# First weight product over the first weights, bias rows on VectorE, projection weights scaled by ScalarE and transposed by DMAs, second x ahead of the scan weights

## What was changed

The product of the three weights (w123) moves over the first feed-forward weights, so the second fold can run among the last scan products. The projection weights come untransposed, are scaled by ScalarE in eight pieces by a scalar per row, and are transposed by eight DMAs. The bias is split by VectorE. Three of the second quarter's four x tiles are loaded ahead of the first scan weights. The third residual x lies over the scan weights. w3 is loaded in quarters, each over a pair of w2 blocks that is used up. VectorE's tree steps are cut into a multiply and an add that wait for their own operands alone, and all engines' orders are written anew.

```diff
-        w123 = nc.alloc_sbuf_tensor_at("w123", [128, 8, D], BF16, offset=ws_base).ap()
+        w123 = nc.alloc_sbuf_tensor_at("w123", [128, 8, D], BF16, offset=xs_base + 2 * 16384).ap()
+        wpn = nc.alloc_sbuf_tensor_at("wpn", [128, 8, 512], F32, offset=xs_base).ap()
+        wstage = nc.alloc_sbuf_tensor_at("wstage", [128, 8, 1024], BF16, offset=xs_base).ap()
+        xthird = nc.alloc_sbuf_tensor_at("xthird", [128, 4, D], F32, offset=ws_base).ap()
...
# SyncE
+            def load_second(q):
+                if q == 0:
+                    e.wait_ge(xn_ready, 12)
+                elif q == 1:
+                    e.wait_ge(wp_turned, 128)
+                else:
+                    wait_full(e, "m", 3, 1, 1)
...
+            def turn_wp(i):
+                e.wait_ge(wp_scaled, i + 1)
+                if i == 0:
+                    e.wait_ge(turned, 16)
+                e.dma_start_transpose(out=wpb[:, :, 128 * i:128 * (i + 1)],
+                                      in_=scaled(i)).then_inc(wp_turned, 16)
...
+            load_wp()
+            load_second(0)
+            for i in range(8):
+                turn_wp(i)
             load_second(1)
             load_second(2)
...
# GpSimd
-            for i in range(4):
-                e.dma_start(out=ws[:, i], in_=ws_d[i]).then_inc(ws_in[i], 16)
-            for jt in range(4):
-                e.dma_start(out=xs[:, SLOT1[1], jt, :],
-                            in_=x_v[1, :, jt // 2, jt % 2, :]).then_inc(x_in[1][jt], 16)
+            for jt in (0, 1, 2):
+                load_first(1, jt)
+            load_ws(0)
+            load_first(1, 3)
+            for i in (1, 3, 2):
+                load_ws(i)
             load_w1(0)
             load_w1(1)
             load_w2(0)
             load_first(2)
             load_w2(1)
-            load_w2(2)
             load_first(3)
             load_w2(3)
-            split_bias()
...
+            load_w3(0)
+            load_w2(2)
+            for i in (1, 2, 3):
+                load_w3(i)
...
# TensorE
             scan_in(0, 0, 1)
+            turn(1, 0)
+            turn(1, 1)
             scan_in(0, 1, 0)
             scan_in(0, 1, 1)
...
             scan_in(2, 1, 1)
+            turn(3, 3)
+            fold2(0)
+            fold2(1)
+            scan_in(3, 0, 0)
+            fold2(2)
+            scan_in(3, 0, 1)
+            fold2(3)
+            scan_in(3, 1, 0)
+            proj(0, 0)
+            scan_in(3, 1, 1)
+            proj(0, 1)
+            fold2(4)
...
# ScalarE
+            def scale_wp(i):
...
+                e.activation(scaled(i), wpn[:, i, :], AF.Copy,
+                             scale=scalec[:, i:i + 1]).then_inc(wp_scaled, 1)
...
# VectorE
-                e.wait_ge(v_step, steps[0])
...
+            def up_mul(q, l):
+
+                if l == 1:
+                    e.wait_ge(normed, 2 * q + 2)
+                    e.wait_ge(scan_done, q)
+                else:
+                    e.wait_ge(v_step, done["up", q, l - 1])
+                done["mul", q, l] = multiply(*tree(q, l))
+
+            def up_add(q, l):
+                dst, _, _, t = operands(*tree(q, l))
+                e.wait_ge(v_step, done["mul", q, l])
+                done["up", q, l] = step(e.tensor_tensor(dst, dst, t, OP.add))
...
-                ins = e.tensor_tensor(wpb[:, i, :], wpx[:, i, :], scaleb, OP.mult)
...
             stats_in(0, 0, 1)
+            split_bias(0)
             stats_in(0, 1, 2)
...
+            stats_in(1, 0, 2)
+            split_bias(4)
+            stats_out(1, 0, 2)
             residual_factors(0)
-            stats_in(1, 0, 2)
+            stats_in(1, 2, 4)
             norm_add(0, 0)
```

More of the change, by code:

```diff
@@ L235, in sync_program @@
             load_second(1)
             load_second(2)
[L237 to L244, removed]
+            for jt in range(4):
+                turn(0, jt)
+            turn(1, 0)
+            store(0, 0)
+            turn(1, 1)
+            turn(1, 2)
+            store(0, 1)
+            turn(1, 3)
+            store(0, 2)
+            turn(2, 0)
+            store(0, 3)
@@ L245, in sync_program @@
+            store(1, 0)
+            turn(2, 1)
+            store(1, 1)
+            turn(2, 2)
+            store(1, 2)
+            turn(2, 3)
+            store(1, 3)
+            for jt in range(4):
+                store(2, jt)
+            for jt in range(4):
+                turn(3, jt)
+            for jt in range(4):
+                store(3, jt)
             for q in range(NQ):
@@ L259, in load_w2, with load_w3, load_first @@
                 e.dma_start(out=w2[:, 2 * i:2 * i + 2], in_=w2_d[:, 2 * i:2 * i + 2]).then_inc(w2_in[i], 16)
-            def load_first(q):
+            def load_w3(i):
+                wait_full(e, "f1", 2 * i + 1)
+                e.dma_start(out=w3[:, 2 * i:2 * i + 2, :],
+                            in_=w3_d[:, 2 * i:2 * i + 2, :]).then_inc(w3_in[i], 16)
+            def load_first(q, *jt):
+                if q == 1:
+                    e.dma_start(out=xs[:, SLOT1[q], jt[0], :],
+                                in_=x_v[q, :, jt[0] // 2, jt[0] % 2, :]).then_inc(x_in[q][jt[0]], 16)
+                    return
                 if q == 2:
-                    for jt in range(4):
-                        e.wait_ge(xn0_ready[jt], 1)
+                    for k in range(4):
+                        e.wait_ge(xn0_ready[k], 1)
                 else:
@@ L296, in pool_program @@
             load_w2(1)
-            load_w2(2)
             load_first(3)
             load_w2(3)
-            split_bias()
[L301 to L315, removed]
+            load_w3(0)
+            load_w2(2)
+            for i in (1, 2, 3):
+                load_w3(i)
+            for n in range(6):
+                rstd2(n)
+            load_last()
+            for n in range(6, 16):
+                rstd2(n)
         def tensor_program(e):
@@ L376, in fold2 @@
                 if cb == 0:
-                    e.wait_ge(w3_in[0], 16)
-                    e.wait_ge(w3_in[1], 16)
+                    for i in range(4):
+                        e.wait_ge(w3_in[i], 16)
                     for eb in range(8):
@@ L424, in tensor_program @@
             e.wait_ge(id_in, 16)
-            for jt in range(0, 4):
+            for jt in range(4):
                 turn(0, jt)
@@ L428, in tensor_program @@
             scan_in(0, 0, 1)
+            turn(1, 0)
+            turn(1, 1)
             scan_in(0, 1, 0)
             scan_in(0, 1, 1)
-            for jt in range(0, 4):
-                turn(1, jt)
+            turn(1, 2)
+            turn(1, 3)
+            scan_in(1, 0, 0)
+            scan_in(1, 0, 1)
             fold1(0)
-            scan_in(1, 0, 0)
+            scan_in(1, 1, 0)
             fold1(1)
-            scan_in(1, 0, 1)
+            scan_in(1, 1, 1)
             fold1(2)
-            scan_in(1, 1, 0)
+            fold1(3)
@@ L439, in tensor_program @@
             turn(2, 0)
-            scan_in(1, 1, 1)
+            fold1(4)
             turn(2, 1)
-            for eb in (3, 4, 5):
-                fold1(eb)
+            fold1(5)
             turn(2, 2)
+            fold1(6)
             turn(2, 3)
-            fold1(6)
             fold1(7)
             scan_in(2, 0, 0)
+            turn(3, 0)
             scan_in(2, 0, 1)
+            turn(3, 1)
             scan_in(2, 1, 0)
-            turn(3, 0)
+            turn(3, 2)
             scan_in(2, 1, 1)
-            for jt in (1, 2, 3):
-                turn(3, jt)
@@ new lines, in tensor_program @@
+            scan_in(3, 0, 0)
[7 more added lines that the diff above has]
+            fold2(4)
+            proj(0, 2)
+            fold2(5)
+            proj(0, 3)
+            fold2(6)
+            proj(1, 0)
+            fold2(7)
+            proj(1, 1)
+            ffn(0, 0)
+            proj(1, 2)
+            ffn(0, 1)
+            proj(1, 3)
+            ffn(0, 2)
@@ L493, in tensor_program @@
+            proj(2, 0)
+            ffn(0, 3)
+            proj(2, 1)
+            ffn(1, 0)
+            proj(2, 2)
+            ffn(1, 1)
+            proj(2, 3)
+            ffn(1, 2)
+            ffn(1, 3)
+            for jt in (0, 1, 2):
+                ffn(2, jt)
+            proj(3, 0)
+            ffn(2, 3)
+            for jt in (1, 2, 3):
+                proj(3, jt)
+            for jt in range(4):
                 ffn(3, jt)
@@ L640, in scalar_program @@
                 turned_out(0, jt)
+            rstd(1, 0, 2)
+            apply1(1, 0)
             m_out(0, 0, 0)
+            apply1(1, 1)
             m_out(0, 0, 1)
+            turned_out(1, 0)
+            rstd(1, 2, 4)
+            turned_out(1, 1)
+            inverse(0, 0)
+            apply1(1, 2)
             m_out(0, 1, 0)
-            rstd(1, 0, 2)
-            inverse(0, 0)
+            apply1(1, 3)
             m_out(0, 1, 1)
-            rstd(1, 2, 4)
-            apply1(1, 0)
-            apply1(1, 1)
@@ L650, in scalar_program @@
```

(302 more changed lines are left out.)

322 lines of the change are left out of this document (142 added, 180 removed), and 25 rows, old and new, of the table order.

## The computation

```python
# per core: x (2048, 1024); k = 256
x = layernorm(x)                      # mean and variance over the row
xn = x * rsqrt(mean(x*x) + 1.19e-7)
M = (xn @ W_m.T).reshape(T, 256, 2, 2)
M = M / max(frobenius_norm(M), 1e-6)
S[t] = M[t] @ M[t-1] @ ... @ M[0]     # a scan of 2x2 matrices, 256 of them side by side
h = (S @ v).reshape(T, 512)
x1 = input + x + out_scale * (h @ W_proj.T)
y = x1 + tanh(((layernorm(x1) @ W) @ A1) @ A2 + bias)
```

## The kernel as it stood

| what | value |
|---|---|
| median of three runs | 282.14 us |
| the profiled execution, its span on the slowest core | 283.41 us, 281.9 us |
| TensorE busy in the span | 221.9 us (79%) |
| VectorE busy | 207.9 us (74%) |
| ScalarE busy | 168.6 us (60%) |
| GpSimd busy | 42.3 us (15%) |
| VectorE in the nine stretches of 20 us from 40 to 220 us | 19.20, 18.61, 17.93, 17.99, 18.50, 19.38, 16.16, 19.27, 18.03 us |
| ScalarE in the five stretches of 20 us from 40 to 140 us | 10.24, 9.59, 19.27, 18.46, 11.63 us |
| TensorE's granted clock, 40 to 60 us and 60 to 80 us | 0.57, 1.00 |

### Its profile

The page is one execution under the profiler, slowest core; times in us unless marked ns, Lnnn a source line. Parts: engine busy times, 40 slices in busy tenths (PEclk is TensorE's granted clock), DMA queues, the critical chain, the costliest instruction groups (busy, mean ns, idle before and its releaser), DMA issues.

```text
span 281.9 us, 3608 instructions; the slowest of 8 cores (271.4 to 281.9 us)
## 1 busy us (share of the span) xinstructions
PE 221.9 (79%) x1056; PEld 102.1 (36%) x1056; DVE 207.9 (74%) x329; ACT 168.6 (60%) x241; POOL 42.3 (15%) x64
## 2 busy tenths in 40 slices
PE   0059922499997789926999999999896799997980
PEld 0043402244453334413444444444342244443430
DVE  0660569999888999889999888899998269653221
ACT  2182557614499998993574447686586135878420
POOL 1370000592000010000000011123331103112000
PEclk9999995589999999975999999999999599999996
DMA  5899999999600008997300079512309940298397
GB/s 67 244 136 177 221 163 172 227 256 255 180 1 0 0 1 226 237 177 195 139 0 2 0 214 295 165 38 42 70 3 300 355 88 1 41 221 211 80 305 266
DMA packets 25850, 40.66 MB, mean 144 GB/s; under 512 B 17891, under 2 KB 17891, under 8 KB 25190
## 3 DMA queue, kind: packets, MB, share of 16 engines
q1 hardware_dynamic: 21648, 23.60, 30.8%
q0 software_dynamic: 3888, 16.78, 28.7%
q10 hardware_dynamic: 294, 0.05, 0.1%
HBM read 36.22 MB, written 8.39 MB: 158 GB/s over the span
## 4 chain that ended last, share of the span: by engine, by line
DVE 30%; PE 27%; DMA 18%; issue 14%; ACT 4%; POOL 2%; SPq 1%; DVEq 1%; ACTq 0%; POOLq 0%
DMA xs<-x 12%; PE ps L383 10%; PE ps L418 8%; DVE tmp L850 6%; DMA xnT<-xn 6%; PE ps L348 6%; DVE ab L848 3%; PE ps L398 3%; DVE P L848 2%; DVE tmp L895 2%; DVE sq L819 2%; DVE P L854 2%; DVE tmp L911 2%; DVE ab L854 1%; ACT bt L622 1%
## 5 line engine op out<-in xcount | busy, mean ns | idle before, releaser
L418 PE MATMUL ps<-w,xnT 128*128 128x512 bf16 x256 | 60.4, 391 | 6.1 <-DMA xnT<-xn 6.1
L348 PE MATMUL ps<-xnT,ws 128*128 128x512 bf16 x256 | 59.5, 393 | 4.8 <-ACT xnT L540 4.8
L334 PE MATMUL ps<-ident_sb,xn 128*128 128x128 bf16 x128 | 13.6, 271 | 35.5 <-ACT xn L520 34.9
L418 PEld LDWEIGHTS ps<-w,xnT 128*128 128x128 bf16 x256 | 25.5, 100 | 38.8 <-issue 10.6
L348 PEld LDWEIGHTS ps<-xnT,ws 128*128 128x128 bf16 x256 | 25.5, 101 | 37.0 <-issue 9.8
L369 PE MATMUL ps<-w,w 128*128 128x512 bf16 x128 | 30.2, 394 | 4.2 <-DMA w<-w_ffn 2.2
L398 PE MATMUL ps<-wpb,hT 128*128 128x512 bf16 x128 | 29.9, 379 | 0.0
L383 PE MATMUL ps<-w,w 128*128 128x512 bf16 x128 | 28.3, 379 | 0.0
L552 ACT ACTIVATE ab<-ps 128x1024 f32<-128x1024 f32 x16 | 16.3, 1021 | 19.8 <-PE ps L348 12.5
L622 ACT ACTIVATE bt<-ps 128x1024 f32<-128x1024 f32 x16 | 16.3, 1016 | 19.4 <-PE ps L418 19.4
L311 POOL TENSOR_SCALAR ve<-ss 128x1 f32<-128x1 f32 x16 | 6.4, 403 | 133.5 <-ACT xn L594 133.5
(11 more groups left out here) (78 smaller groups left out, 309.1 us busy)
## 6 DMA issues: line engine op xcount, KB each, us to landing
xs<-x SPq DMA_DIRECT2D x3, 2048.0 KB, 11.2
y<-xs SPq DMA_DIRECT2D x12, 512.0 KB, 5.3
xs<-x POOLq DMA_DIRECT2D x2, 2048.0 KB, 32.3
xs<-x SPq DMA_DIRECT2D x4, 512.0 KB, 10.2
ws<-w_scan POOLq DMA_DIRECT2D x4, 512.0 KB, 11.9
xs<-x POOLq DMA_DIRECT2D x4, 512.0 KB, 19.5
w<-w_ffn1t POOLq DMA_DIRECT2D x2, 1024.0 KB, 32.6
w<-w_ffn POOLq DMA_DIRECT2D x4, 512.0 KB, 41.1
```

The lines of the kernel that those rows point to most:

```text
L334: mm = e.transpose(out[:, 128 * g:128 * (g + 1)], xn1[:, jt, 128 * g:128 * (g + 1)], ident[:, :])
L348: mm = e.matmul(pair("m", q, h, ep)[:, 512 * e2:512 * (e2 + 1)], ws[:, job, e2, g, :], xnT[:, q % 2, g, :], start=(g == 0), stop=(g == 7))
L418: mm = e.matmul(pair("f", q, jt)[:, 512 * c:512 * (c + 1)], xnT[:, q % 2, g, 128 * jt:128 * (jt + 1)], w123[:, g, 512 * c:512 * (c + 1)], ...
```

## Expected

The prediction took VectorE's four scans to lead from about 44 us, with TensorE waiting in turns. Its terms, 1.5 + 4.9 + 4.5, about 11 us off 282.1, gave 271 us, between 261 and 283.

## Timing with the edit

Run time went down by 6.5%.

The changed kernel takes 264.46 us in the median of its runs, the kernel before 282.92 us beside it; the ratio is 0.9351, with a 95% interval from 0.9258 to 0.9443. The slowest core's span went from 281.9 to 262.8 us.

A forecast was written before the change was run, and what follows sets the result against it.

The forecast's parts named there:

- From 44 us on VectorE's scans lead, and TensorE has gaps to spare: VectorE's four scans lead from about 44 us, busy 165.1 of 180 us between 40 and 220 us; TensorE waits in turns.
- The second fold shortens the end only as far as VectorE comes sooner: Second weight fold no longer waits for the last scan products; fills TensorE, gains only what VectorE gains; no size of its own.
- The scalings removed from VectorE are worth 4.9 us: Projection-weight scaling leaves VectorE, 4.9 us off; ScalarE gets eight half-size pieces of about 0.63 us each.
- The second x ahead of the scan weights is worth 1 to 2 us: At the start, second x some ten us earlier, last scan weight at about 39 us; next tree level 1 to 2 us earlier.
- Of VectorE's idle time 4 to 5 us should close, by spreading multiplies and adds: Between 40 and 220 us VectorE stood still 15 us; spread multiplies and adds should close 4 to 5 us.
- About 41 us behind the last cast, nearly unchanged: After the last scan, whose cast begins at 240.4 us, some 41 us remain, expected nearly unchanged.
- The strongest way to the other side: ScalarE overloaded by eight scalings, added transposes among queued loads; projection, residuals, stores late: about 288 us; slower by over 2%: 0.16.
- The sum of about 11 us: Whole kernel: 1.5 (second x) + 4.9 (scalings) + 4.5 (idle time closed), about 11 us off 282.1.

## Afterwards

### Why the prediction was right on the time, and which of its terms were not

**The outcome.** The kernel went from 282.9 to 264.3 us; 271 us was forecast, faster, with 261 to 283 us as the range. So 18.6 us were gained where about 11 had been added up. No single part made the gain: TensorE and VectorE were both shortened. Each part undone alone in the changed kernel cost: the second weight fold put back behind the last scan products, with the older orders that suit it, 6.7 us (271.0 us); four VectorE operations in place of the removed scalings of the projection weights 4.5 us (268.8 us); the scan weights loaded ahead of the second x again 3.9 us (268.2 us); the bias split back on GpSimd 3.2 us (267.5 us). The largest piece, and so the main cause as far as the runs tell, is the second fold among the last scan products. The four sum to 18.3 us, but that they come so near to 18.6 us is chance: such costs need not add up, the first and the third hold orders of other engines as well, and a fifth part, the earlier load of the last x, took 4 to 5 us off when it was made alone in the kernel before.

**"From 44 us on VectorE's scans lead, and TensorE has gaps to spare."** Half right. VectorE had little to spare: 4.9 us of added operations made the changed kernel 4.5 us slower. They did it by way of TensorE, which then waited 3.2 us at 175 us for a copy by ScalarE that stood behind a residual of VectorE. But TensorE's gaps were not to spare. In the kernel before, it stood idle for 7.7 us between 120 and 130 us, waiting for rows that ScalarE normalized, and ran without a wait from there to 203 us, so that the delay was carried along. VectorE hid this, since it was late as well.

**"The second fold shortens the end only as far as VectorE comes sooner."** This is the step that failed. With the fold put back and the orders of before behind it, VectorE's last scan ended only 2.5 us later (3.2 us on the median of the eight cores), and the kernel was 6.7 us slower: TensorE waited 4.0 us ahead of the last scan products, ran them at a granted clock of 0.89, and came 4.6 us late to the last projection. The change of address that looks like bookkeeping (the product no longer lies over the scan weights) is what allows the fold's new place. It does not explain all of the wait that went: even with the fold put back, the last scan products began at 123.2 us and not at 130.15 us, since the fourth quarter's rows were turned earlier; what brought them forward was not undone alone. A first version of that run, whose orders behind the fold did not suit, took 277.6 us, with VectorE idle 7.3 us for a tanh; half of its loss went when the orders were made to suit.

**"The scalings removed from VectorE are worth 4.9 us."** About right: four operations of the same length, put near the old places, cost 4.5 us. ScalarE took eight of 0.72 us at 120 to 131 us, not the 0.63 us of the forecast; TensorE had no wait in that time.

**"The second x ahead of the scan weights is worth 1 to 2 us."** It did not come where it was expected, and its size stays open. The first scan ends at 96.8 us after and 96.9 us before: next to nothing was gained there, although 6.4 us of slowed VectorE operations (below) had gone from it. The second half's normalization started at 53.2 us, where 51 to 52 us had been forecast, because the last weights landed at 40.3 us, and VectorE's idle time in that scan rose by 3.9 us. What did come is an earlier start of the second quarter's products, at 51.5 instead of 60.2 us. With the scan weights first again in the changed kernel, these products started 3.5 us later than that, VectorE stood still 6.7 us for their squares in the middle of the first scan, all four scans ended 3.3 to 3.4 us later, and the kernel took 3.9 us longer. VectorE's order there was made for the early start, so no run shows what the loads' order is worth by itself.

**Left out: GpSimd beside VectorE.** In the kernel before, five tree steps took 6.4 us longer than their like while GpSimd split the bias. That stood in the trace before the forecast: one group of four products of 128x1024 had a mean of 1,700 ns, where an undisturbed one takes 1.22 us. Back on GpSimd in the changed kernel, the split cost 3.2 us. The Trainium skill, in GPSIMD Engine Reference, section "8. Key points", says that GpSimd shares its SBUF interfaces with VectorE and contends with VectorE instructions that have two SBUF inputs; by that rule, the trace agrees, since the slow operations are of that kind.

**"Of VectorE's idle time 4 to 5 us should close, by spreading multiplies and adds."** The size came out by luck. From 40 us to the end of the last scan VectorE's idle time (stretches less busy time) went from 22.5 to 16.9 us, but it rose by 3.9 us in the first scan and fell by 6.8 us in the last. There the kernel before waited 7.2 us for a tanh, from 220.7 us on and so outside the stretch up to 220 us from which the forecast counted its idle time. The tanh was late behind transposes that shared the DMA engines with the load of the last x, issued at 209.0 us. With that load alone moved forward to 193.8 us, the kernel before took 277.0 us, 4 to 5 us less, and that wait was gone. The Trainium skill, in DMA: Bandwidth & Descriptors, section "Issuing engines are not separate DMA queues", says that DMAs started by SyncE and GpSimd run on the same 16 engines and interleave; the trace agrees, with transposes landing after 6.4 to 10.8 us beside that load. What spreading alone brings was not tried.

**"About 41 us behind the last cast, nearly unchanged."** Right. From the start of that cast to the end it was 41.5 us before and 39.9 us after. Counted from the end of the last scan the slowest core gained 4.1 us (43.0 to 38.9 us), but the median of the eight cores only about 1 us.

**The strongest way to the other side**, ScalarE overloaded by the scalings and transposes late, did not come: TensorE never waited for the projection weights.

**The time itself.** That 264.3 us lies in the range owes something to its width. The sum of about 11 us fell some 7 us short; the fold beyond VectorE's gain and GpSimd's interference, both of which it had at nothing, added to the gain and did not take from it.

### What to carry to other kernels

When two engines lead in turns, an idle stretch of one is not spare because the other has more busy time: ask what the first would start late behind it, and whether work without that dependence can fill it; a buffer's address may be the only thing in the way. In a list of groups, look for one shape with two mean times, and for what another engine did at that moment. Moving a large load away from small transfers that something waits for is a change of one number, and worth trying alone. When one step is put back as a test, put back the order that belongs to it too, or the test measures the misfit: the fold put back alone lost 13.3 us, with orders to suit 6.7 us.

### What the runs showed of the hardware that was not expected

GpSimd's elementwise work slowed VectorE's operations of 1.22 us to 1.87 to 3.15 us, and one of 2.29 us to 3.77 us; both engines show as busy in that time, so it shows as long operations, not as waits. In the kernel before each of the five slow ones ends 1.07 to 1.09 us after the GpSimd operation beside it ends, as if the two had taken turns. A 2 MB load beside the transposes of 128x1024 bf16 tiles made them land after 6.4 to 10.8 us; their median over the changed kernel is 3.2 us. After a wait of 4.0 us in the run with the fold put back, TensorE's four products took 15.7 us at a mean granted clock of 0.89, a mean of time at 1.2 and at 2.4 GHz; at 1.00 throughout, four that follow one another take 4 x 3.45 us = 13.8 us.
